# Fused attention and FFN: GpSimd normalizes the last 12 tiles, ten down tiles loaded ahead

**Profiler page.** How to read it: one execution, slowest core, us unless ns; L and a number is a source line. 1 busy time by engine, 2 the same in 40 slices (tenths; PEclk the granted TensorE clock), 3 DMA queues, 4 the chain that set the end, 5 groups by cost and what they waited for, 6 DMA issues and landing times.

```text
span 1693.5 us, 34915 instructions; the slowest of 8 cores (1688.5 to 1693.5 us)
## 1 busy us (share of the span) xinstructions
PE 1654.9 (98%) x11373; PEld 851.3 (50%) x11373; DVE 992.6 (59%) x2196; ACT 786.5 (46%) x953; POOL 142.5 (8%) x284
## 2 busy tenths in 40 slices
PE   7999989999999999999999999999999999999998
PEld 4544545445555555555555555555555555554443
DVE  5444475647565756566656656575667466745433
ACT  3336676645445544554445444554445444532111
POOL 2111020012010001000100000000000010001000
PEclk9999999999999999999999999999999999999999
DMA  9799886499916562555346533654274516440521
GB/s 198 174 209 187 172 194 143 121 245 228 249 57 193 171 197 71 172 172 180 95 158 185 175 115 121 205 177 129 88 216 154 174 63 202 156 142 26 184 90 50
DMA packets 158190, 264.04 MB, mean 156 GB/s; under 512 B 14144, under 2 KB 79296, under 8 KB 156992
## 3 DMA queue, kind: packets, MB, share of 16 engines
q1 hardware_dynamic: 140960, 228.25, 44.2%
q0 software_dynamic: 14176, 23.07, 9.9%
q10 hardware_dynamic: 2880, 10.49, 2.1%
HBM read 251.79 MB, written 45.09 MB: 175 GB/s over the span
## 4 chain that ended last, share of the span: by engine, by line
PE 88%; DVE 5%; issue 3%; DMA 3%; ACT 1%; ACTq 0%; POOL 0%; DVEq 0%; SPq 0%; POOLq 0%
PE F L564 20%; PE F L546 18%; PE F L535 18%; PE O L514 12%; PE S L495 7%; PE F L456 4%; PE F L450 4%; PE tp L424 2%; PE O L450 1%; PE O L456 1%; PE O L535 1%; DMA wgu<-gu_bf 1%; DVE bnB L718 1%; DMA wk<-mk 1%; DVE th L866 1%
## 5 line engine op out<-in xcount | busy, mean ns | idle before, releaser
L652 ACT ACTIVATE E<-S 128x2048 bf16<-128x2048 f32 x256 | 480.5, 1877 | 521.0 <-PE S L497 520.3
L546 PE MATMUL F<-x2T,wgu 128*128 128x512 bf16 x1536 | 363.5, 380 | 0.0
L564 PE MATMUL F<-wd_sb,hT 128*128 128x512 bf16 x1536 | 348.8, 379 | 0.0
L535 PE MATMUL F<-x2T,wgu 128*128 128x512 bf16 x1440 | 342.2, 380 | 3.8 <-DMA wgu<-gu_bf 3.8
L514 PEld LDWEIGHTS O<-vt,E 128*128 128x128 bf16 x4096 | 270.5, 98 | 115.8 <-issue 3.2
L514 PE MATMUL O<-vt,E 128*128 128x128 bf16 x4096 | 310.6, 219 | 1.1 <-DVE y L753 1.0
L564 PEld LDWEIGHTS F<-wd_sb,hT 128*128 128x128 bf16 x1536 | 144.5, 98 | 172.4 <-issue 15.7
L535 PEld LDWEIGHTS F<-x2T,wgu 128*128 128x128 bf16 x1440 | 127.7, 98 | 199.4 <-issue 69.1
L546 PEld LDWEIGHTS F<-x2T,wgu 128*128 128x128 bf16 x1536 | 143.5, 98 | 142.1 <-issue 0.8
L764 DVE RECIPROCAL rsx<-accx 128x1 f32<-128x1 f32 x256 | 41.5, 162 | 273.6 <-ACT E L652 273.3
L774 DVE TENSOR_SCALAR vt<-vt,rsx 128x512 bf16<-128x512 bf16 x477 | 166.6, 350 | 49.9 <-DVE rsx L764 44.8
(11 more groups left out here) (99 smaller groups left out, 1215.3 us busy)
## 6 DMA issues: line engine op xcount, KB each, us to landing
wgu<-gu_bf SPq DMA_DIRECT2D x192, 512.0 KB, 4.3
vt<-v_d SPq DMA_DIRECT2D x477, 128.0 KB, 3.5
x<-x SPq DMA_DIRECT2D x32, 512.0 KB, 6.8
out<-x SPq DMA_DIRECT2D x31, 512.0 KB, 4.7
gu_bf<-gu POOLq DMA_DIRECT2D x24, 512.0 KB, 12.9
xl<-x ACTq DMA_DIRECT2D x20, 512.0 KB, 12.4
v_d<-vst SPq DMA_DIRECT2D x8, 1024.0 KB, 10.5
qk<-qk_d SPq DMA_DIRECT2D x14, 512.0 KB, 5.2
```

Of the source, the lines that this page charges most:

```text
L535: mm = t.matmul(bank[:, :], wgu[i % 4][:, 128 * dt:128 * (dt + 1)], x2T[n % 2][:, 512 * dt:512 * (dt + 1)], start=dt == 0, stop=dt == 7)
L546: mm = t.matmul(F[1][:, :], wgu[i % 4][:, 1024 + 128 * dt:1024 + 128 * (dt + 1)], x2T[n % 2][:, 512 * dt:512 * (dt + 1)], start=dt == 0, s ...
L564: mm = t.matmul(F[half][:, :], hT[:, 512 * ht + 128 * j:512 * ht + 128 * (j + 1)], wd[:, 1024 * ht + 512 * half:1024 * ht + 512 * (half + 1)],
L652: a.activation(to, S[:, :], AF.Exp, scale=0.125, accum_out=accx[:, K % 16:K % 16 + 1]).then_inc(act_exp, 1)
```

**Timings so far.**

| what | value |
|---|---|
| time, median of 3 | 1696.21 us (1694.45 to 1697.37) |
| the profiled execution's own time | 1695.1 us |
| its span, slowest core (core 3) | 1693.5 us; the eight cores 1688.5 to 1693.5 us |
| PE busy | 1654.9 us (98%) |
| DVE, ACT, POOL busy | 992.6 us (59%), 786.5 us (46%), 142.5 us (8%) |
| chain that ended last, by engine | PE 88%, DVE 5%, issue 3%, DMA 3%, ACT 1% |
| ScalarE's normalization of one tile (L627) | 1.24 us, 32 times |
| GpSimd's root and shift for one tile (L907, L912) | 0.58 and 0.26 us, 32 times each |
| DMA `xl<-x` issued by ScalarE, 512 KB | 12.4 us to landing |
| DMA issue of the last gu_bf conversion | 280.6 us |
| first and last DMA issue of wd (L1008) | 343.7 and 444.5 us |

**Task.**

```python
def _layernorm(x, axis=-1, eps=1e-5):
    m = jnp.mean(x, axis=axis, keepdims=True)
    v = jnp.var(x, axis=axis, keepdims=True)
    return (x - m) / jnp.sqrt(v + eps)
...
q = (x @ Mq).reshape(B, H, C, K)          # B=16, C=2048, D=1024, H=8, K=64
k = (x @ Mk).reshape(B, H, C, K)
v = (x @ Mv).reshape(B, H, C, V)          # V=128
scores = jnp.einsum('bhqk,bhck->bhqc', q, k).reshape(B * H, C, C)
att = jax.nn.softmax(scores / jnp.sqrt(jnp.float32(K)), axis=1)
...
gate = jnp.einsum('bsd,hd->bsh', x, wg)   # weights dequantized from int32, HIDDEN=3072
up = jnp.einsum('bsd,hd->bsh', x, wu)
h = jax.nn.silu(gate) * up
return jnp.einsum('bsh,dh->bsd', h, wd)
...
x = x + _layernorm(_L0_attn_ref(_layernorm(x), Mq, Mk, Mv))
x = x + _layernorm(_L0_ffn_ref(_layernorm(x), w_gate, w_up, w_down))
```

**Change tried.** GpSimd normalizes tiles 20 to 31 itself, in one operation each (subtract the mean, multiply by the root, bf16 out), right after the root, and makes no shift for them. ScalarE skips these normalizations and issues the load of tile T+4 in the slot after T's transpose. The order of the slots changes: blocks 6 and 7 are no longer interleaved, and the transposes of tiles 28 to 31 stand ahead of or behind units 33, 37, 41 and 45 instead of 33, 35, 37 and 38. `wd` moves ahead of `hT` in SBUF. GpSimd issues ten of the 24 wd loads in steps 37 to 41, two to a step, once the last transpose and block 7's keys are done; the other 14 go one to a step (u = 1 to 14) instead of 24 over 20 steps. The values of the second column half are read from their staging buffer up to step 21 instead of 26. In the first part, tp(7) moves one unit later.

```diff
@@ slot_order
-    ahead += halves[0][:6] + [tp(6)] + halves[0][6:] + [tp(7)] + halves[1]
+    ahead += halves[0][:6] + [tp(6)] + halves[0][6:7] + [tp(7)] + halves[0][7:] + halves[1]
...
-    for pair in ((4, 5), (6, 7)):
-        units += [qk(blk, w, i) for blk in pair for w in range(2) for i in range(4)]
-        units += [val(blk, j, c) for blk in pair for j in range(4) for c in range(2)]
-
-    turn_at = {(1, 3, 5, 6)[j] + first: 20 + 4 * b + j for b, first in enumerate((0, 24, 32)) for j in range(4)}
+    for part in ((4, 5), (6,), (7,)):
+        units += [qk(blk, w, i) for blk in part for w in range(2) for i in range(4)]
+        units += [val(blk, j, c) for blk in part for j in range(4) for c in range(2)]
+
+    turn_at = {u: 20 + i for i, u in enumerate((1, 3, 5, 6, 25, 27, 29, 30, 33, 37, 41, 45))}
...
-DIRECT = (8, 27)
+DIRECT = (8, 22)
...
     wgu = [sb(f"wgu{i}", [128, 2048], BF16) for i in range(4)]
+    wd = sb("wd_sb", [128, NHT * 1024], BF16)
     hT = sb("hT", [128, NHT * 512], BF16)
-    wd = sb("wd_sb", [128, NHT * 1024], BF16)
@@ tensor
-                    t.wait_ge(act_xn, s.T + 1)
+                    if s.T < POOL_XN:
+                        t.wait_ge(act_xn, s.T + 1)
+                    else:
+                        t.wait_ge(pool_xn, s.T - POOL_XN + 1)
@@ scalar, copy_slot
                 for T in NORM_AT.get(p, []):
+                    if T >= POOL_XN:
+                        continue
                     normalize(T)
...
+                s = SLOTS[p - 1]
+                if s.kind == "tp" and POOL_XN <= s.T < 28:
+                    a.wait_ge(pool_xn, s.T - POOL_XN + 1)
+                    load_x(s.T + 4)
@@ gpsimd
             def layernorm1(T):
+                s = T % 4
                 g.wait_ge(dve_varA, T + 1)
-                root(rsA, vfA, T % 4)
-                shift(nbA, mvA, rsA, T % 4, pool_A)
+                root(rsA, vfA, s)
+                if T < POOL_XN:
+                    shift(nbA, mvA, rsA, s, pool_A)
+                else:
+                    g.wait_ge(pe_slot, TP_AT[T - 4] + 1)
+                    g.wait_ge(pool_rs, roots[0])
+                    g.tensor_scalar(xn[s][:, :], xl[s][:, :], mvA[:, 2 * s:2 * s + 1], rsA[:, s:s + 1],
+                                    AL.subtract, AL.mult).then_inc(pool_xn, 1)
...
+            def load_wd(c):
+                g.dma_start(wd[:, 1024 * c:1024 * (c + 1)], wd_hbm[c, :, :]).then_inc(q_wd, 16)
...
+                if K >= LEAD - WD_EARLY // 2:
+
+                    g.wait_ge(pe_slot, max(TP_AT[31], qk_slots(7, 1)[-1]) + 1)
+                    for c in range(2):
+                        load_wd(2 * (K - LEAD) + WD_EARLY + c)
...
-                if n == 0 and 1 <= u <= 20:
+                if n == 0 and 1 <= u <= NHT - WD_EARLY:
                     if u == 1:
                         wait_ramp(g)
                     g.wait_ge(pe_gate, u + 1)
-                    for c in range(24 * (u - 1) // 20, 24 * u // 20):
-                        g.dma_start(wd[:, 1024 * c:1024 * (c + 1)], wd_hbm[c, :, :]).then_inc(q_wd, 16)
+                    load_wd(WD_EARLY + u - 1)
```

More of the change, by code:

```diff
@@ L28 @@
 LEAD = 42
+POOL_XN = 20
+WD_EARLY = 10
 SLOTS_PER_BLK = 32
@@ L276, in build @@
     pool_io, pool_rs = sem("pool_io"), sem("pool_rs")
+    pool_xn = sem("pool_xn")
     pool_A, pool_B, pool_C = sem("pool_A"), sem("pool_B"), sem("pool_C")
@@ L685, in _ @@
                     else:
-                        a.wait_ge(act_xn, 32)
+                        a.wait_ge(act_xn, POOL_XN)
+                        a.wait_ge(pool_xn, 32 - POOL_XN)
                     a.wait_ge(pe_gate, i + 1)
@@ L1118, in _ @@
                     if i == 0:
-                        sp.wait_ge(act_xn, 32)
+                        sp.wait_ge(act_xn, POOL_XN)
+                        sp.wait_ge(pool_xn, 32 - POOL_XN)
                         sp.wait_ge(pe_slot, TP_AT[31] + 1)
```

**Forecast.** TensorE was taken to bound the kernel, with gains only where it idles or runs at a lowered clock. The sum was 1696.2 - 3.5 + 1, about 1693.7 us, with a range of 1686.5 to 1701 us.

**Effect.** Slower: a run takes 0.56% more time than it did.

The changed kernel took 1705.19 us (median of 6, 1702.34 to 1707.53), the kernel before 1696.12 us beside it: a ratio of 1.0056, 95% interval 1.0043 to 1.0069. It is slower by 9.1 us. Some executions in the experiments fell in a slower state, one die at a lower clock; the medians there count them, while the ratios, their intervals and the mean cores do not.

What follows compares the result with a forecast made beforehand.

Steps and rivals of the forecast that it cites:

- faster by over 0.2%: Whole kernel: the outcome given the highest chance, 0.44, against 0.34 for within 0.2% and 0.22 for slower by over 0.2%.
- The crowd of eight transposes: At 217 to 260 us: spread transposes and less ScalarE work recover TensorE's idle time and lowered clock, 3.5 us won.
- GpSimd's operation: Normalization on 128x1024, which had no measured row: with three slots of lead it may take 3 us unseen.
- The wait for the gate and up weights: Start of the FFN, 3.76 us before, from full DMA engines: may stay or grow, plus 1 us on balance.
- 19 us of DMA work: The ten early down tiles: about 1.9 us of all DMA engines each, 19 us together.
- about 10 us of room before 340 us: DMA engines from about 315 us: 4 + 4.7 + 1.7 us free for the early down tiles.
- 5 us that might be won: The favourable end for the gate and up weight wait, against 8 us lost at the other end.
- The way to the other side: At step 44 SyncE waits for held-up value stores, delaying weight loads by the 9 us backlog: about 1701.7 us; no chance given.

**Why the prediction was wrong.**

It said 1693.7 us, in a range of 1686.5 to 1701 us, and faster by over 0.2% as the likeliest case; measured were 1705.19 us. The main cause of the measured outcome is the ten down tiles loaded ahead: they filled the DMA engines, and the gate and up weights that TensorE needs next landed late. Without them the changed kernel took 1700.31 us beside 1698.67 us for the kernel before, a ratio of 1.0009 instead of 1.0056, and put alone into the kernel before they cost 0.25%.

Two terms of the sum failed. The gain of 3.5 us at the transposes came out at nothing, and the wait for weights cost about 5.5 us of the mean core instead of 1 us. The rest of the 11.5 us between 1693.7 and 1705.19 us is mostly spread between the cores, which had no term: the slowest core's span lies 5.8 us above the mean core's in the changed kernel, and 3.1 to 3.9 us in the kernel before.

- **The crowd of eight transposes at 217 to 260 us, 3.5 us to be won.** The sum took GpSimd's normalization and the new order of the slots as one gain. They are two terms of opposite sign. GpSimd's normalization alone wins 0.27%, 3.7 us of the mean core, in the place that was named: at 240 to 250 us TensorE was busy for 8.63 us at a clock of 1.00, where it had 7.47 us at 0.83. The new order alone loses 0.18%, 2.1 us of the mean core. It wins 1.5 us in the crowd, idle time that GpSimd's normalization also wins, and loses 3.2 us in the 26 us behind it. There TensorE's waits went from 0.2 to 2.6 us: a transpose waits 1.6 us for ScalarE's eviction of values, and a value matmul 0.8 us for an eviction by VectorE that stands behind 1.3 us of a tile's statistics. With GpSimd normalizing, the waits in this place are still 2.2 us. The reads from staging buffers, shortened by five steps in the same edit, were not tried apart. Order and normalization together left a ratio of 1.0009, not a gain of 3.5 us.
- **GpSimd's operation, put at 3 us and unseen.** It took 3.78 us, longer than supposed, and was nearly unseen: TensorE waited 0.2 us for it in all, in the mean core.
- **The wait for the gate and up weights, plus 1 us on balance.** This is the step that failed most. Its pieces hold up in the main: 19 us of DMA work, measured 16 us; about 10 us of room before 340 us; value stores in the same stretch. They give a backlog of 6 to 9 us. The prediction then set against it 5 us that might be won, for which no row spoke; it had itself noted that for the first steps of the FFN the old schedule, too, issued one down tile a step. The engines were full up to 360 us, so the backlog went into tiles that TensorE needs. Measured in the mean core were 7.9 us lost between steps 44 and 46 of attention, the third and the fifth beside the FFN, of which 2.5 us came back later, as the kernel before has its own wait there. In the slowest core it was a wait of 7.29 us with about 2 us of lowered clock behind it.
- **The way to the other side, 1701.7 us.** It stood outside the prediction's own range, which ended at 1701 us. It was near by luck, and its path was wrong. It kept the 3.5 us of gain, which did not come, and took 9 us of backlog, where the mean core lost about 5.5 us. It had SyncE stand behind the late value stores at its wait for them, two steps into the FFN. They were late, 25 us instead of 13 us, but the tile that TensorE waited for had been issued 18.6 us before SyncE left that wait, and 13.9 us or more before it on every core. And with no down tiles issued for four steps after the early ten, which takes no work off the stores, the kernel took 1701.18 us and got 2.3 us of the mean core back, from the waits behind 360 us only.

Four early tiles instead of ten, 7.6 us of work by the estimate, made no loss (1696.86 us, ratio 0.9993, 0.9983 to 1.0003). That the threshold lies where the room ends is borne out by these three amounts, zero, four and ten, and by no finer ones.

The Trainium skill, in "DMA: Bandwidth & Descriptors", section "Queues, rings and completion order", says that each DMA engine goes round-robin between the queue rows it has work for, packet by packet. By that rule a queue full of tiles that nobody needs yet takes turns with the one tile that TensorE waits for, and the trace agrees: from 332 to 338 us the queue of the down tiles and that of the weights and stores moved 0.58 MB each, and the weight tile issued at 332.4 us, 17 us after eight of the early tiles, took 22.75 us to land. This is half of the way only. From 338 us on the down tiles were all but through, and until 350 us the queue of the weights and stores kept the engines full by itself. The two value stores, issued before that weight tile and held up by the down tiles, landed at 350.9 us, the tile at 355.1 us. So the backlog was handed on, from the down tiles to the stores and from these to the weights; no run tells the two steps apart.

What stays open is why the slowest core lost more than the mean: 9.1 us of time against about 5.5 us of the mean core (by another pairing of executions 6.6 us), with a wait for weights of 5.7 us on one core and of 13.0 us on another in the same execution.

**What to carry to other kernels.**

Before a prefetch is moved forward, add up its DMA time, the free DMA time between its new place and the first load that is needed soon, and count the difference as a wait; a gap in the DMA share is worth only its own length, here room for four tiles and not for ten. Split a change that does several things into signed terms, one for each: here the best part alone, GpSimd's normalizing, made the kernel 0.27% faster, and lay hidden under two losses. Two changes that aim at the same idle time cannot both have it. An engine that was busy for only 18.5 of 120 us in the stage (GpSimd before, 140 to 260 us) may take an operation three times as long as its owner's, if the result is not the last thing that the next engine waits for.

**What the runs showed of the hardware.**

One GpSimd `tensor_scalar` with two operand columns on 128x1024, f32 to bf16, took 3.78 us, against 1.24 us for ScalarE's activation and 0.81 us for VectorE's operation of the same form on the same shape. The Trainium skill's "GPSIMD Engine Reference", section "4.1 Engine selection", calls one-input operations on GpSimd roughly line-rate; here it was 4.7 times VectorE's time, and the measurement decides.

Beside it, VectorE's bf16 scaling of 128x512 was at times held up. By tile, before on core 3 and after on core 2, in ns min, median and max:

```profile
L774 DVE TENSOR_SCALAR vt<-vt,rsx x477: 343/352/356, 180.9 to 1515.9; 128x512 bf16<-128x512 bf16 x159
L771 DVE TENSOR_SCALAR vt<-vst,rsx x35: 343/348/355, 146.5 to 273.3; 128x512 bf16<-128x512 bf16 x35
```

```profile
L789 DVE TENSOR_SCALAR vt<-vt,rsx x482: 337/353/1233, 179.6 to 1526.3; 128x512 bf16<-128x512 bf16 x161
L786 DVE TENSOR_SCALAR vt<-vst,rsx x30: 343/348/997, 144.7 to 246.3; 128x512 bf16<-128x512 bf16 x30
```

The longest went from 356 to 1233 ns, while the median stayed. The same maximum, 1233 ns, stands in the trace with GpSimd's normalization alone, so it comes with that operation and not with the order. Of the 65 of these operations that took over 420 ns on the eight cores after, 56 ran beside a normalization on GpSimd; before, there was none so long. VectorE's busy time grew by 4.8 us between these two cores, by 3.9 us in the mean of the eight, and the normalization paid in spite of it.
